# Eight-core macaron block: a shorter tail of the first feed-forward, fp4 rounding from ScalarE's magnitude, and one variance for two layer norms

## The edit

- The tail of f: Wo times Wff is formed once at the start (a turn and a product on TensorE, each copied by ScalarE). Each pass multiplies the values' sums once by Wo and once by that product. The turn and copies of z are gone, and so is the scaling of Wff's result by the first norm; both norms' squares come from bn_stats and bn_aggr on the PSUM banks, the second is bounded by the first, and one power gives the scale that gelu applies as it reads PSUM. Wff's result goes to f_av or a_av in place of a bank of the ring.
- fp4 rounding: the number added and taken away again is now |y| times a constant from ScalarE, bounded from below by VectorE's first operand, in place of the exponent's bits on VectorE with a ScalarE Relu (tiles of h) or a VectorE multiplication (x, weights).
- The double layer norm in stage two: the second variance is worked out from the first, with no statistics of the normed tile; ScalarE reads x for it.
- The order tables of stage one are new in all five lists; those of stage two lose the steps that are gone and get six size_x steps on ScalarE, for example:

```diff
 STAGE2_ACT = """
-    silu:0.0-2 q_xT:1 magic:0.0 silu:0.3 magic:0.1 silu:1.0 magic:0.2 silu:1.1 magic:0.3 hT:0.0-2 magic:1.0-1 hT:0.3
+    silu:0.0-2 size_x:1 q_xT:1 magic:0.0 silu:0.3 magic:0.1 silu:1.0 magic:0.2 silu:1.1 magic:0.3 hT:0.0-2 magic:1.0-1 hT:0.3 size_x:2
...
-EXPONENT = 0x7F800000
-MAGIC = 1.5 * 2.0 ** 22
-W4_LOADS, W4_STEPS, W4_COPIES = 5, 10, 4
+HIGH = 2.0 ** 22 * (1 - 2.0 ** -20)
+LOWEST = HIGH * (1 + 2.0 ** -19)
+W4_LOADS, W4_STEPS, W4_COPIES = 5, 8, 4
...
+        def ff_bank(n):
+
+            return (f_av if n == 1 else a_av)[:, :]
...
-            def l2_norm(n, i):
-
-                pool.wait_ge(f_ssq_bounded[i], n + 1)
+            def l2_norm(n):
+
+                pool.wait_ge(f_t_measured, T_STEPS * (n + 1))
                 if n >= 1:
-                    pool.wait_ge((f_z_done[1], f_gelu_done)[i], n)
-                pool.tensor_tensor(f_rn[:, i, :], f_ssq[:, i, :], neg_half[:, :], ALU.pow).then_inc(f_rn_done[i], 1)
+                    pool.wait_ge(f_gelu_done, n)
+                pool.tensor_tensor(f_rn[:, :], f_bounded[:, :], neg_half[:, :], ALU.pow).then_inc(f_rn_done, 1)
 
...
                 act.wait_ge(f_av_pe, HALVES * (n + 1))
                 if n >= 1:
                     act.wait_ge(f_wo_pe, n)
+                    act.wait_ge(f_ff_pe, n)
                 act.activation(f_u[:, :], f_av[:, :], ACT.Copy).then_inc(f_u_done, 1)
 
-            def f_turned_z(n):
-                act.wait_ge(f_zT_pe, n + 1)
-                if n >= 1:
-                    act.wait_ge(f_ff_pe, n)
-                act.activation(f_zT[:, :], bank("zT", n), ACT.Copy).then_inc(f_zT_done, 1)
+            def f_turned_wo():
+                act.wait_ge(f_woT_pe, 1)
+                act.activation(f_woT[:, :], bank("woT", 0)[:, 0:P], ACT.Copy).then_inc(f_woT_done, 1)
+
+            def f_wo_times_wff():
+                act.wait_ge(f_wf_pe, 1)
+                act.activation(f_w[:, :], bank("wf", 0)[:, 0:D], ACT.Copy).then_inc(f_wf_done, 1)
 
             def f_gelu(n):
 
-                act.wait_ge(f_rn_done[1], n + 1)
-                act.wait_ge(f_z_done[1], n + 1)
+                act.wait_ge(f_rn_done, n + 1)
                 if n >= 1:
                     act.wait_ge(f_x_updated, n)
                 for t in range(NT):
-                    last = act.activation(f_gelu_z[:, t, :], f_z2[:, t, :], ACT.Gelu, scale=f_rn[:, 1, t:t + 1])
+                    last = act.activation(f_gelu_z[:, t, :], ff_bank(n)[:, t * D:(t + 1) * D], ACT.Gelu,
+                                          scale=f_rn[:, t:t + 1])
...
-            def f_squares(n, i, z):
-
-                if n >= 1:
-                    dve.wait_ge(f_rn_done[i], n)
+            def mean_squares(n, i, src, measured, each):
+
                 for t in range(NT):
-                    dve.tensor_tensor_reduce(f_sq[:, t, :], z[:, t, :], z[:, t, :], 1.0, 0.0, ALU.mult, ALU.add,
-                                             f_ssq[:, i, t:t + 1]).then_inc(f_ssq_done[i], 1)
-                dve.wait_ge(f_ssq_done[i], NT * (n + 1))
-                dve.tensor_scalar(f_ssq[:, i, :], f_ssq[:, i, :], EPS_L2 * EPS_L2, None, ALU.max).then_inc(f_ssq_bounded[i], 1)
-
-            def f_z_of(n):
+                    dve.bn_stats(f_bnst[:, i, t, :], src[:, t * D:(t + 1) * D]).then_inc(measured, 1)
+                dve.wait_ge(measured, each * n + NT)
+                for t in range(NT):
+                    dve.bn_aggr(f_mv[:, i, t, :], f_bnst[:, i, t, :]).then_inc(measured, 1)
+                dve.wait_ge(measured, each * n + 2 * NT)
+                dve.tensor_tensor(f_ms[:, i, :, 0], f_mv[:, i, :, 0], f_mv[:, i, :, 0], ALU.mult).then_inc(measured, 1)
+                dve.wait_ge(measured, each * n + 2 * NT + 1)
+                dve.tensor_tensor(f_ms[:, i, :, 0], f_ms[:, i, :, 0], f_mv[:, i, :, 1], ALU.add).then_inc(measured, 1)
+                dve.wait_ge(measured, each * n + 2 * NT + 2)
+
+            def f_norm_of_z(n):
+
                 dve.wait_ge(f_wo_pe, n + 1)
                 if n >= 1:
-                    dve.wait_ge(f_zT_pe, n)
-                dve.tensor_copy(f_z[:, :, :], bank("wo", n).rearrange("p (t d) -> p t d", d=D)).then_inc(f_z_done[0], 1)
-                dve.wait_ge(f_z_done[0], n + 1)
-                f_squares(n, 0, f_z)
-
-            def f_z2_of(n):
+                    dve.wait_ge(f_t_measured, T_STEPS * n)
+                mean_squares(n, 0, bank("wo", n), f_z_measured, Z_STEPS)
+                dve.tensor_scalar(f_least[:, :], f_ms[:, 0, :, 0], D * EPS_L2 * EPS_L2, SMALLEST,
+                                  ALU.mult, ALU.max).then_inc(f_z_measured, 1)
+
+            def f_norm_of_t(n):
 
                 dve.wait_ge(f_ff_pe, n + 1)
-                dve.wait_ge(f_rn_done[0], n + 1)
                 if n >= 1:
-                    dve.wait_ge(f_gelu_done, n)
-                for t in range(NT):
-                    last = dve.tensor_scalar(f_z2[:, t, :], bank("ff", n)[:, t * D:(t + 1) * D], f_rn[:, 0, t:t + 1], None, ALU.mult)
-                last.then_inc(f_z_done[1], 1)
-                dve.wait_ge(f_z_done[1], n + 1)
-                f_squares(n, 1, f_z2)
+                    dve.wait_ge(f_rn_done, n)
+                mean_squares(n, 1, ff_bank(n), f_t_measured, T_STEPS)
+                dve.wait_ge(f_z_measured, Z_STEPS * (n + 1))
+                dve.scalar_tensor_tensor(out=f_bounded[:, :], in0=f_ms[:, 1, :, 0], scalar=float(D), in1=f_least[:, :],
+                                         op0=ALU.mult, op1=ALU.max).then_inc(f_t_measured, 1)
...
+                    if q == 0 and n == 2:
+                        pe.wait_ge(f_gelu_done, 2)
...
+                    else:
+                        pe.wait_ge(f_gelu_done, 1)
...
+            def f_turn_wo():
+                dst = take("woT", 0, 0, f_woT_done, 1)
+                pe.wait_ge(f_wo_loaded, 16 * (HG + 1))
+                pe.transpose(dst[:, 0:P], f_wo[:, :], ident[:, :]).then_inc(f_woT_pe, 1)
+
+            def f_wo_by_wff():
+                dst = take("wf", 0, 0, f_wf_done, 1)
+                pe.wait_ge(f_woT_done, 1)
+                pe.matmul(dst[:, 0:D], f_woT[:, :], f_wff[:, :], start=True, stop=True).then_inc(f_wf_pe, 1)
+
             def f_project_out(n):
-                dst = take("wo", n, 0, f_z_done[0], n + 1)
-                if n == 0:
-                    pe.wait_ge(f_wo_loaded, 16 * (HG + 1))
+
+                dst = take("wo", n, 0, f_z_measured, Z_STEPS * n + NT)
                 pe.wait_ge(f_u_done, n + 1)
                 project_tokens(dst, f_u, f_wo[:, :], f_wo_pe)
 
-            def f_turn_z(n):
-                dst = take("zT", n, 0, f_zT_done, n + 1)
-                pe.wait_ge(f_z_done[0], n + 1)
-                turn(dst, lambda t: f_z[:, t, :], f_zT_pe)
-
             def f_project_ff(n):
-                dst = take("ff", n, 0, f_z_done[1], n + 1)
-                pe.wait_ge(f_zT_done, n + 1)
-                project_tokens(dst, f_zT, f_wff[:, :], f_ff_pe)
+
+                pe.wait_ge(f_u_done, n + 1)
+                if n == 0:
+                    pe.wait_ge(f_wf_done, 1)
+                if n == 2:
+                    pe.wait_ge(a_u_done, NB * NG)
+                if n == 3:
+                    pe.wait_ge(f_gelu_done, 3)
+                project_tokens(ff_bank(n), f_u, f_w[:, :], f_ff_pe)
...
+def x_size(act, qx, n):
+
+    act.wait_ge(qx["divided"], n + 1)
+    act.activation(qx["m"][:, 0:x_width(n)], qx["y"][:, 0:x_width(n)], ACT.Abs, scale=HIGH).then_inc(qx["magic"], 1)
+
+
 def x_round(dve, qx, n):
 
     y, m = (qx[name][:, 0:x_width(n)] for name in "ym")
-    dve.wait_ge(qx["divided"], n + 1)
-    dve.tensor_scalar(m.bitcast(U32), y.bitcast(U32), EXPONENT, None, ALU.bitwise_and).then_inc(qx["exponent"], 1)
-    dve.wait_ge(qx["exponent"], n + 1)
-    dve.tensor_scalar(m, m, 1.0, MAGIC, ALU.max, ALU.mult).then_inc(qx["magic"], 1)
     dve.wait_ge(qx["magic"], n + 1)
-    dve.tensor_tensor(y, y, m, ALU.add).then_inc(qx["shifted"], 1)
+    dve.scalar_tensor_tensor(out=y, in0=m, scalar=LOWEST, in1=y, op0=ALU.max, op1=ALU.add).then_inc(qx["shifted"], 1)
     dve.wait_ge(qx["shifted"], n + 1)
-    dve.tensor_tensor(y, y, m, ALU.subtract).then_inc(qx["rounded"], 1)
+    dve.scalar_tensor_tensor(out=y, in0=m, scalar=LOWEST, in1=y, op0=ALU.max, op1=ALU.subtract).then_inc(qx["rounded"], 1)
...
             def q_magic(n, t):
 
-                act.wait_ge(h_exponent, NT * n + t + 1)
-                act.activation(hm[t][:, :], hm[t][:, :], ACT.Relu, bias=minus_magic[:, 0:1],
-                               scale=MAGIC).then_inc(h_magic, 1)
+                act.wait_ge(h_divided, NT * n + t + 1)
+                act.activation(hm[t][:, :], hy[t][:, :], ACT.Abs, scale=HIGH).then_inc(h_magic, 1)
...
             def stats_of_x(n):
                 dve.wait_ge(q_x_updated, n + 1)
+                if n >= 1:
+                    dve.wait_ge(l_shift_done[1], n)
                 l_stats(n, 0, lambda t: x[:, unit_cols(n, t)])
-
```

(129 more changed lines are left out.)

96 lines of the change are left out of this document (35 added, 61 removed).

## The program it belongs to

```python
# x: 16 x 512 x 128
def f(x):                                  # L0_ffn, 16 heads, called twice
    q, k, v = heads(x @ Wq), heads(x @ Wk), heads(x @ Wv)
    attn = softmax(einsum('bqd,bkd->bkq', q, k) / sqrt(128))
    z = merge(einsum('bkq,bkv->bqv', attn, v)) @ Wo
    z = z / maximum(norm(z), 1e-12)
    z = z @ Wff
    z = z / maximum(norm(z), 1e-12)
    return gelu(z)
def fp4_linear(x, w): return quantise(x) @ quantise(w).T    # blocks of 16, scale = max|x| / 6, grid 0 .. 6
def fp4_ffn(x): return fp4_linear(silu(fp4_linear(x, w_gate)) * fp4_linear(x, w_up), w_down)
x = x + 0.5 * f(ln(x))
x = x + causal_sparse_attention(ln(x))
x = x + 0.5 * f(ln(x))
x = x + 0.5 * fp4_ffn(ln(x))
x = ln(x) + linear_attention(ln(ln(x)))  + mlp(...)         # x = x + L1_attn(ln(x)); L1_attn adds its own input
x = x + 0.5 * fp4_ffn(ln(x))
```

## Where the time went without the edit

| what | us |
|---|---|
| median time of 3 runs | 500.18 |
| span of the profiled execution, slowest core | 496.1 (the cores: 489.8 to 496.1) |
| busy: PE, DVE, ACT, POOL | 370.8, 409.0, 319.0, 170.9 |
| 35 to 90 us (f passes): DVE, ACT busy | 50.3, 52.7 of 55 |
| 310 to 345 us (end of stage one): DVE, ACT busy | 25.3, 20.2 of 35 |
| 400 to 430 us (linear attention): DVE, POOL busy | 27.5, 23.4 of 30 |
| 460 to 496 us (last fp4 feed-forward): PE, DVE, POOL busy | 23.3, 24.5, 18.0 of 36 |

### Its profile

How to read it: one execution, slowest core, us unless ns; L and a number is a source line. 1 busy time by engine, 2 the same in 40 slices (tenths; PEclk the granted TensorE clock), 3 DMA queues, 4 the chain that set the end, 5 groups by cost and what they waited for, 6 DMA issues and landing times. The chain is left out here.

```text
span 496.1 us, 6939 instructions; the slowest of 8 cores (489.8 to 496.1 us)
## 1 busy us (share of the span) xinstructions
PE 370.8 (75%) x2032; PEld 163.2 (33%) x2032; DVE 409.0 (82%) x954; ACT 319.0 (64%) x808; POOL 170.9 (34%) x256
## 2 busy tenths in 40 slices
...
GB/s 115 121 162 155 151 1 1 1 54 120 104 3 2 88 147 46 29 96 157 0 1 153 124 1 1 2 0 16 49 2 1 0 0 0 1 2 0 1 1 43
DMA packets 18176, 24.20 MB, mean 49 GB/s; under 512 B 3767, under 2 KB 15418, under 8 KB 17274
## 3 DMA queue, kind: packets, MB, share of 16 engines
...
...
## 5 line engine op out<-in xcount | busy, mean ns | idle before, releaser
L614 ACT ACTIVATE exps<-ring,f_negmax 128x512 f32<-128x512 f32 x256 | 172.7, 773 | 20.7 <-DVE f_negmax L810 19.4
L810 DVE TENSOR_REDUCE f_negmax<-ring 128x1 f32<-128x512 f32 x256 | 157.0, 676 | 18.3 <-PE ring L1006 18.1
L1006 PE MATMUL ring<-qs,ks 125*128 125x512 bf16 x256 | 85.6, 402 | 30.9 <-ACT exps L614 26.0
L614 ACT ACTIVATION_READ_ACCUMULATOR exps<-ring,f_negmax 128x1 f32 x256 | 74.9, 292 | 0.0
L1017 PE MATMUL f_av<-exps,f_vs 128*32 128x512 f32 x512 | 69.9, 644 | 5.8 <-POOL f_vs L535 5.7
L1006 PEld LDWEIGHTS ring<-qs,ks 125*128 125x128 bf16 x256 | 21.9, 98 | 110.8 <-ACT exps L614 92.6
L535 POOL TENSOR_TENSOR f_vs<-f_v,f_inv 128x64 f32<-128x64 f32 x32 | 9.4, 294 | 137.8 <-DVE f_inv L817 137.8
L896 DVE TENSOR_REDUCE a_mx<-ring 128x1 f32<-128x384 f32 (+3 forms) x88 | 49.9, 629 | 5.9 <-PE ring L1035 5.7
L1033 PE MATMUL ring<-ks,qs 125*128 125x128 bf16 (+3 forms) x128 | 28.3, 301 | 3.2 <-DMA qs<-scratch_q 1.5
L2055 PE MATMUL s_down<-wdT,s_hqT 128*128 128x128 f32 (+1 forms) x96 | 20.1, 374 | 5.4 <-ACT s_hqT L1717 5.4
L1017 PEld LDWEIGHTS f_av<-exps,f_vs 128*32 128x32 f32 x512 | 12.5, 113 | 32.2 <-issue 19.5
...
## 6 DMA issues: line engine op xcount, KB each, us to landing
...
```

The costliest lines, as they stand in the source:

```text
L614: act.activation(pt[q % NBUF][:, j, i * SEQ:(i + 1) * SEQ], bank("f_scores", n, r), ACT.Exp, bias=f_negmax[:, r % 16:r % 16 + 1], accum_ou ...
L810: dve.tensor_reduce(f_negmax[:, r % 16:r % 16 + 1], bank("f_scores", n, r), AX.X, ALU.max, negate=True).then_inc(f_max_done, 1)
L1006: pe.matmul(dst, ks[b][0:MROW, h, kb * P:(kb + 1) * P], qs[b][0:MROW, h, :], start=True, stop=True).then_inc(f_sc_pe, 1)
```

## Measured

New time over old: 0.9659, so faster.

The kernel after takes 481.69 us (median of 4 runs, 481.18 to 482.79), 0.9659 of the time before, with a 95% interval of 0.9625 to 0.9693; that is a gain of about 17 us. Some executions fall into a slower state of the chip, at a lower granted clock: the ratios are estimated from the others alone and are not quotients of two medians, and the times of the experiments leave two slow ones out. The forecast was 488 us with a range of 481 to 496.5 us: the time lies in the range, 0.7 us above its lower end, but the gain is some one and a half times the 12 us forecast, and its parts are not those of the sum.

A forecast was written before the change was run, and what follows sets the result against it. VectorE was taken to bound most of what the change touches, with ScalarE's exponentials as full in the f passes. Gains of 3 + 1 + 2.5 + 5.5 = 12 us gave 488 us, range 481 to 496.5 us.

The forecast's parts named there:

- 3 us for tails and order: Tails of f: VectorE gains next to nothing, most of what goes lies beside the exponentials; with the new order, 3 us gained.
- the strongest way to the other side: Stage one's new order: an in-order list waiting ahead of exponentials stalls 3 to 5 us in each of four passes; about 505 us.
- The head: 1 us gained was forecast: Head of the kernel: two passes over the weights leave VectorE, 1 us gained.
- The end of stage one: 2.5 us forecast: Exposed end of stage one: the last tail and the chain that rounds x both get shorter, 2.5 us gained.
- Stage two: 5.5 us forecast: VectorE loses 6.3 us of exponents, about 3 of statistics and aggregations, about 3 of rounding passes; about half comes through, 5.5 us.

## Looking back

### Why the prediction was right in the total and wrong in its parts

**The main cause: the new order of stage one, together with the tail that it was made for.** With the five order tables of stage one put back, and all else new, the kernel takes 495.75 us, 0.9962 of before, in place of 481.76 us (0.9674, the kernel after timed again): 0.0288 of 498 us, 14 of the 16 us that it gains on that chip, hang on the order, and that is net of what the order loses in the head. The stretch from the first exponential to the last copy of f's value sums takes 293.6 us before in the median of the eight cores, 293.7 with the new tail alone, 284.1 with the new order and the old tail, and 275.9 with both. So 9.5 us come with the order alone, nothing with the tail alone, and some 8 us only with both. Core 0, on which the single figures here are read, would give 12.9, 1.6 and 4.8 us: it is among the slowest before (295.6) and the fastest with the new order and the old tail (282.7). The old tail's steps were put into the new order by hand (a first placing took 285.0 us in the median), so the order's own share may be larger.

**What the order takes away is waiting more than work.** VectorE's work in that stretch falls from 249.55 to 244.75 us on core 0; 14.5 of the 19.3 us are its idle time. Its wait for scores ahead of f's maxima is 17.0 us before, 18.3 with the new tail in the old order, 11.3 with the old tail in the new order and 8.0 after. The engines wait for each other in a circle here, since ScalarE's wait for those maxima falls too, from 20.0 to 8.5 us, and so does TensorE's for a bank of scores that ScalarE's exponentials hold, from 26.0 to 20.8 us. Which of the five lists matters most was not tried, nor whether the tail is worth more in the new order because Wff's result no longer takes a bank of the ring.

**Not the clock, for the most part.** TensorE's mean granted clock in that stretch is 0.96 before and 0.98 after on core 0, and its busy time falls from 251.27 to 239.53 us with nearly the same number of matmul records (1578 and 1562). But where the mean clock is the same 0.97, the stretch takes 292.5 to 293.2 us on four cores before and 277.5 us on one core after. Between cores of either of these two kernels, whose clocks differ by up to 0.02, it differs by 3.1 us at most. What part of the rest came through the clock was not separated.

**The step that failed: 3 us for tails and order.** The forecast found rightly that VectorE's work in the tails hardly falls, and concluded that little would come of it: 3 us for the shorter tails and the new order together. The term measured 19.3 us on core 0 and 17.7 in the median of the cores. The waits of the kernel before had the figure that was not used: VectorE idle for 17.0 us before maxima of f's scores and 5.8 us before those of the attention, in lists that a new order changes throughout. As the strongest way to the other side the forecast named stalls from the new order; in the f passes and the attention the stalls went the other way.

**The head: 1 us gained was forecast, up to 5.6 us were lost.** The first exponential moved from 30.8 to 36.4 us on core 0 (29.9 to 31.9 over the cores before, 31.1 to 36.4 after). The new order puts two zeroings of 3.51 us on GpSimd beside VectorE's normalisation of the second sequence, which took 1.94 us before and 8.65 us after. With the zeroings alone moved behind the splits, it took 1.95 us, the first exponential started at 28.9 to 29.9 us, and the kernel took 476.49 us, by the ratios 4.9 us less than the kernel after. So the gain that was forecast was there, and the zeroings more than took it back.

**The end of stage one: 2.5 us forecast, 1.6 us measured** (15.5 to 13.9 us on core 0, 15.0 to 13.8 on most others). With the old tail in the new order and the shorter rounding kept it took 14.1 us on core 0, so little of this came from the tail.

**Stage two: 5.5 us forecast, about 1 us measured.** VectorE's work fell from 124.53 to 115.05 us on core 0, 9.5 us where 12 had been counted, but stage two took 151.2 us before and 152.2 us after there, and 152.4 and 151.0 us in the median of the cores; at the same mean granted clock of 0.74 it took 152.4 to 152.5 us on six cores before and 150.6 to 152.3 us on seven after. The forecast did not look where ScalarE's list would take the new magnitude: VectorE waited for it 8.2 us in all on core 0, 4.38 us of that in the rounding of x's fourth unit, the first of the final feed-forward, where it stood behind four gelu steps. With that one step ahead of the gelus, stage two took 147.0 us and the kernel 478.39 us: the 5.5 us were there, and the waits gave them back.

That the time came within the range is luck, since the misses were of both signs: far too little for the order, too much for head and stage two. On core 0 the parts add up to the 14.3 us between its spans of 495.4 and 481.1 us: 19.3 gained, 5.6 lost, 1.6 gained and 1.0 lost.
